# A four-layer graph network on one core: reordering a turn of the last layer's attention on TensorE, with outputs scaled one turn later

**Trace summary.** One profiled execution on the slowest core, in us unless ns is written; L12 is line 12 of the kernel. 1 busy time (PEld: TensorE's weight loads), 2 busy tenths in 40 slices (PEclk: granted clock), 3 DMA queues, 4 the chain that ended last, 5 costly groups with the idle time before them and its releaser, 6 DMA issues. The chain is left out here.

```text
span 1496.9 us, 27798 instructions
## 1 busy us (share of the span) xinstructions
PE 1414.8 (95%) x9561; PEld 1184.6 (79%) x9561; DVE 1073.8 (72%) x2017; ACT 976.4 (65%) x1826; POOL 467.0 (31%) x494
## 2 busy tenths in 40 slices
PE   4999969999999999999999999999998999999997
PEld 2766669888888888888888888888876888888886
DVE  3899989766666765666657667566658888887885
ACT  4888766555555655556556556565557887887875
POOL 2689868600000100100000001001015655655554
PEclk9999989999999999999999999999998999999998
DMA  9100000000000000000000000000000000000000
GB/s 304 36 0 0 0 1 1 1 1 1 0 1 0 0 0 0 0 0 0 0 0 0 0 0 0 0 0 1 0 1 8 27 23 21 21 28 21 21 25 32
DMA packets 23087, 21.63 MB, mean 14 GB/s; under 512 B 3329, under 2 KB 22145, under 8 KB 23041
## 3 DMA queue, kind: packets, MB, share of 16 engines
q1 hardware_dynamic: 23040, 21.05, 4.3%
HBM read 12.66 MB, written 8.39 MB: 14 GB/s over the span
## 5 line engine op out<-in xcount | busy, mean ns | idle before, releaser
L197 POOL TENSOR_TENSOR l_ve<-l_mv,eps 128x4 f32<-128x4 f32 x32 | 6.4, 200 | 789.3 <-DVE l_mv L189 789.2
L1526 POOL TENSOR_TENSOR l_logit<-l_logit,l_top 128x512 f32<-128x512 f32 x128 | 131.9, 1041 | 91.0 <-DVE l_top L1570 86.7
L1177 DVE TENSOR_TENSOR l_aT_lo<-l_pT,l_aT_hi 128x512 fp32r<-128x512 f32 x94 | 63.6, 690 | 130.8 <-ACT l_aT_hi L1092 130.8
L1565 DVE TENSOR_TENSOR l_logit<-l_pS,mask 128x512 f32<-128x512 f32 x128 | 84.8, 684 | 43.2 <-PE l_pS L1353 43.1
L1185 DVE TENSOR_TENSOR l_d<-l_hv,l_hT 128x1024 f32<-128x1024 f32 x48 | 58.9, 1228 | 77.2 <-ACT l_hv L1100 76.4
L1100 ACT ACTIVATE l_hv<-l_pH,bh 128x512 f32<-128x512 f32 x96 | 66.0, 688 | 71.2 <-PE l_pH L959 71.2
L1106 ACT ACTIVATE l_hT_hi<-l_hT 128x512 fp32r<-128x512 f32 x64 | 39.6, 634 | 103.2 <-DVE l_hT L1193 103.2
L1474 ACT ACTIVATE l_prob<-l_logit 128x512 f32<-128x512 f32 x128 | 80.8, 631 | 39.1 <-POOL l_logit L1526 36.5
L1092 ACT ACTIVATE l_aT_hi<-l_pT 128x512 fp32r<-128x512 f32 x94 | 54.2, 592 | 68.0 <-PE l_pT L999 68.0
L999 PEld LDWEIGHTS l_pT<-adjT,l_nat 128*128 128x128 f32 x752 | 90.4, 191 | 5.2
L1468 ACT ACTIVATE l_probT<-l_pT 128x512 f32<-128x512 f32 x128 | 69.7, 601 | 35.4 <-PE l_pT L1367 35.4
(11 more groups left out here) (259 smaller groups left out, 4564.4 us busy)
## 6 DMA issues: line engine op xcount, KB each, us to landing
x_stream<-in_x SPq DMA_DIRECT2D x16, 512.0 KB, 8.5
out<-x_stream SPq DMA_DIRECT2D x32, 256.0 KB, 2.1
l_raw_w<-in_L_gnn_w_w SPq DMA_DIRECT2D x3, 512.0 KB, 8.1
l_raw_u<-in_L_gnn_u_w SPq DMA_DIRECT2D x2, 256.0 KB, 8.6
a_bc<-in_L_gnn_a SPq DMA_DIRECT2D x1, 256.0 KB, 4.3
W<-in_L_gnn_W SPq DMA_DIRECT2D x1, 256.0 KB, 4.9
l_L_gnn_Wq<-in_L_gnn_Wq SPq DMA_DIRECT2D x1, 256.0 KB, 8.1
l_L_gnn_Wk<-in_L_gnn_Wk SPq DMA_DIRECT2D x1, 256.0 KB, 7.5
```

What stands on the lines that cost most here:

```text
L1177: dve.tensor_tensor(aT[1][:, k, :], pT[k][:], aT[0][:, k, :].bitcast(F32), ALU.subtract).then_inc(a_lo_ready, 1)
L1526: pool.tensor_tensor(logit[:, r], logit[:, r], bcast(top[:, r], N), ALU.subtract).then_inc(shifted, 1)
L1565: dve.tensor_tensor(logit[:, r], pS[r][:].rearrange("p (m n) -> p m n", n=N), bcast_mid(c.mask[:], M), ALU.add).then_inc(masked, 1)
```

**Old kernel.**

| what | value |
|---|---|
| median of 3 executions | 1498.84 us (1497.26 to 1498.95) |
| the profiled execution | 1498.63 us; span 1496.9 us |
| mean granted PE clock | 0.986 |
| PE busy | 1414.8 us (95%) |
| VectorE (DVE) busy | 1073.8 us (72%) |
| ScalarE (ACT) busy | 976.4 us (65%) |
| GpSimd (POOL) busy | 467.0 us (31%) |
| busy of 40.00 us, 1340 to 1380 us, in the last layer | PE 38.59, DVE 33.49, ACT 32.42, POOL 24.95 |

**Computes.**

```python
h = jnp.maximum(_layernorm(x), 0.0);  x = x + L0(h, adj)   # graph attention
h = jnp.maximum(_layernorm(x), 0.0);  x = x + L1(h, adj)   # graph convolution
h = jnp.maximum(_layernorm(x), 0.0);  x = x + L2(h, adj)   # gated graph network, 3 steps
h = jnp.maximum(_layernorm(x), 0.0);  x = x + L3(h, adj)   # the layer that the change touches
# L3, with x of shape (64, 128, 256), 8 heads of 32:
q = (x @ Wq + bq).reshape(b, n, H, HD)    # k and v alike
scores = einsum('bqhd,bkhd->bhqk', q, k) / sqrt(HD) + (1.0 - adj) * -1e9
attn = softmax(scores)
out = einsum('bhqk,bkhd->bqhd', attn, v).reshape(b, n, d)
return out @ Wo + bo
```

**Change tried.** The diff reorders the last layer alone. In a turn PE first transposes the reciprocal row sums of the turn before (`spread_totals(U - 1)`, moved from its end there), then transposes all four heads' probabilities in a row, into the banks pT[1], pW, pT[0], pT[1] (before: pT[0] and pT[1] in turn, two heads ahead of the scores and two behind them). Scores of U + 1 and the product with the values follow; then all fp32r products stand together: queries, outputs of U - 1, keys for e = 0; first half of the values, outputs of U - 1, second half for e = 1, and the token transposes at the end, which now go to pS[2] and pS[3]. Accordingly, ScalarE copies the spread sums and the scaled outputs of U - 1 in turn U, VectorE scales the outputs one turn later, and ScalarE's copies of queries, values, tokens and keys are interleaved with single exponentials. The number of matmuls, copies and other operations is the same.

```diff
--- before.py
+++ after.py
@@ -1270,6 +1270,7 @@
         pS = [bank(f"pS{r}") for r in range(HR)]
         pT = [bank(f"pT{k}") for k in range(2)]
         pO, pW = bank("pO"), bank("pW")
+        turned_banks = [pT[1], pW, pT[0], pT[1]]
...
@@ -1299,7 +1300,7 @@
 
         def token_banks(g):
 
-            return pT if isinstance(g, int) and g == 1 else [pS[2], pW]
+            return pT if isinstance(g, int) and g == 1 else pS[2:]
 
         @block.tensor
         def _(pe):
@@ -1308,31 +1309,32 @@
                 pe.wait_ge(normed, g * GB + GB)
                 banks = token_banks(g)
                 if banks is not pT:
-                    pe.wait_ge(masked, (2 * g - 2) * HR + 3)
-                    pe.wait_ge(x_ready, 2 * g - 3)
+                    pe.wait_ge(masked, (2 * g - 2) * HR + 4)
                 for k in range(C):
                     for b in range(GB):
                         last = pe.transpose(banks[k][:, b * N:b * N + N], xn[:, b, k * 128:k * 128 + 128], c.ident[:])
                     last.then_inc(t_ready, 1)
 
-            def queries_and_keys(g):
+            def queries(g):
 
                 pe.wait_ge(hT_hi_ready, g * C + C)
                 pe.wait_ge(hT_lo_ready, g * C + C)
                 for co in range(C):
                     pe.wait_ge(masked, (2 * g - 1) * HR + co + 1)
                     project_feature(pe, pS[co], c.wq, hT, co).then_inc(q_ready, 1)
+
+            def keys(g):
+
                 for co in range(C):
                     pe.wait_ge(masked, (2 * g - 1) * HR + co + 3)
                     project_feature(pe, pS[2 + co], c.wk, hT, co).then_inc(k_ready, 1)
 
-            def values(g):
-
-                for half in range(2):
-                    pe.wait_ge(masked, 2 * g * HR + half + 1)
-                    for b in (2 * half, 2 * half + 1):
-                        last = project_values(pe, pS[half], c.wv, hT, b)
-                    last.then_inc(v_ready, 1)
+            def values(g, half):
+
+                pe.wait_ge(masked, 2 * g * HR + half + 1)
+                for b in (2 * half, 2 * half + 1):
+                    last = project_values(pe, pS[half], c.wv, hT, b)
+                last.then_inc(v_ready, 1)
 
...
                 if e:
                     pe.wait_ge(v_taken, g * 2 + 2)
                     if exists(g + 1):
-                        pe.wait_ge(hT_hi_ready, (g + 1) * C + 1)
-                        pe.wait_ge(hT_lo_ready, (g + 1) * C + 1)
+                        pe.wait_ge(hT_hi_ready, (g + 1) * C + C)
+                        pe.wait_ge(hT_lo_ready, (g + 1) * C + C)
...
-            def probabilities(U, p, heads):
-
-                for r in heads:
+            def probabilities(U, p):
+
+                for r in range(HR):
                     pe.wait_ge(prob_ready, U * HR + r + 1)
                     if r == 0:
+                        need(pe, probT_ready, (U - 1) * HR + 4)
+                    elif r == 1:
+                        need(pe, x_ready, U - 1)
+                    elif r == 2:
                         need(pe, spread_ready, U)
                     else:
-                        need(pe, probT_ready, (U - 1) * HR + 4 if r == 1 else U * HR + r - 1)
+                        pe.wait_ge(probT_ready, U * HR + 1)
                     for m in range(M):
-                        last = pe.transpose(pT[r % 2][:, m * N:m * N + N], prob[p][:, r, m, :], c.ident[:])
+                        last = pe.transpose(turned_banks[r][:, m * N:m * N + N], prob[p][:, r, m, :], c.ident[:])
                     last.then_inc(pt_ready, 1)
 
...
@@ -1398,6 +1404,7 @@
             def spread_totals(U):
 
                 pe.wait_ge(wide_ready, U + 1)
+                pe.wait_ge(probT_ready, U * HR + 3)
...
@@ -1407,29 +1414,34 @@
             def turn(g, e):
                 U = 2 * g + e
                 nxt = coming(g, e)
-                probabilities(U, e, (0, 1))
+                later = not isinstance(g, int) or U > 0
+                if later:
+                    spread_totals(U - 1)
+                probabilities(U, e)
                 if nxt:
                     scores(*nxt)
-                probabilities(U, e, (2, 3))
-                if e == 0 and exists(g + 1):
-                    pe.wait_ge(hT_hi_ready, (g + 1) * C + C)
-                    pe.wait_ge(hT_lo_ready, (g + 1) * C + C)
-                if not isinstance(g, int) or U > 0:
+                attend(g, e)
+                if exists(g + 1):
+                    if e == 0:
+                        queries(g + 1)
+                    else:
+                        values(g + 1, 0)
+                if later:
                     project_outputs(U - 1)
-                attend(g, e)
-                spread_totals(U)
-                if e == 0 and exists(g + 1):
-                    queries_and_keys(g + 1)
-                elif exists(g + 1):
-                    values(g + 1)
-                    if exists(g + 2):
-                        turn_tokens(g + 2)
+                if exists(g + 1):
+                    if e == 0:
+                        keys(g + 1)
+                    else:
+                        values(g + 1, 1)
+                        if exists(g + 2):
+                            turn_tokens(g + 2)
 
             scores(0, 0)
             turn_tokens(1)
             pe.wait_ge(hT_hi_ready, 2 * C)
             pe.wait_ge(hT_lo_ready, 2 * C)
             over_turns(pe, turn)
+            spread_totals(2 * G - 1)
             project_outputs(2 * G - 1)
 
         @block.scalar
@@ -1447,15 +1459,13 @@
...
-            def take_queries(g):
-                for k in range(C):
-                    act.wait_ge(q_ready, g * C + k + 1)
-                    take_query(act, c, qT, pS[k], k).then_inc(qT_ready, 1)
-
-            def take_keys(g):
-                for k in range(C):
-                    act.wait_ge(k_ready, g * C + k + 1)
-                    take_key(act, c, kT, pS[2 + k], k).then_inc(kT_ready, 1)
+            def take_queries(g, k):
+                act.wait_ge(q_ready, g * C + k + 1)
+                take_query(act, c, qT, pS[k], k).then_inc(qT_ready, 1)
+
+            def take_keys(g, k):
+                act.wait_ge(k_ready, g * C + k + 1)
+                take_key(act, c, kT, pS[2 + k], k).then_inc(kT_ready, 1)
 
             def take_values(g, half):
                 act.wait_ge(v_ready, g * 2 + half + 1)
@@ -1465,7 +1475,7 @@
                 need(act, pv_ready, U)
                 for r in range(HR):
                     act.wait_ge(pt_ready, U * HR + r + 1)
-                    act.activation(probT[:, r, :], pT[r % 2][:], ACT.Copy).then_inc(probT_ready, 1)
+                    act.activation(probT[:, r, :], turned_banks[r][:], ACT.Copy).then_inc(probT_ready, 1)
 
...
@@ -1492,31 +1502,44 @@
             def turn(g, e):
                 U = 2 * g + e
                 nxt = coming(g, e)
+                later = not isinstance(g, int) or U > 0
+                if later:
+                    take_spread(U - 1)
                 take_probabilities(U)
+                if later:
+                    take_outputs(U - 1)
                 widen_totals(U)
                 if exists(g + 2):
-                    norm(g + 2, (2 * e, 2 * e + 1))
+                    norm(g + 2, (3,) if e else (0, 1, 2))
+                if exists(g + 1):
+                    if e == 0:
+                        take_queries(g + 1, 0)
+                    else:
+                        take_values(g + 1, 0)
                 if nxt:
-                    exponentials(U + 1, 1 - e, (0, 1))
-                take_spread(U)
+                    exponentials(U + 1, 1 - e, (0,))
+                if e == 0 and exists(g + 1):
+                    take_queries(g + 1, 1)
                 if nxt:
-                    exponentials(U + 1, 1 - e, (2, 3))
+                    exponentials(U + 1, 1 - e, (1,))
+                if e and exists(g + 1):
+                    take_values(g + 1, 1)
+                if nxt:
+                    exponentials(U + 1, 1 - e, (2,))
+                if e and exists(g + 2):
+                    take_tokens(g + 2)
+                if nxt:
+                    exponentials(U + 1, 1 - e, (3,))
                 if e == 0 and exists(g + 1):
-                    take_queries(g + 1)
-                elif exists(g + 1):
-                    take_values(g + 1, 0)
-                take_outputs(U)
-                if e == 0 and exists(g + 1):
-                    take_keys(g + 1)
-                elif exists(g + 1):
-                    take_values(g + 1, 1)
-                    if exists(g + 2):
-                        take_tokens(g + 2)
+                    take_keys(g + 1, 0)
+                    take_keys(g + 1, 1)
 
             norm(1, range(GB))
             take_tokens(1)
             exponentials(0, 0, range(HR))
             over_turns(act, turn)
+            take_spread(2 * G - 1)
+            take_outputs(2 * G - 1)
 
         @block.gpsimd
         def _(pool):
```

(16 more changed lines are left out.)

**Outcome.** About level: a run takes 0.38% more time than it did.

The changed kernel takes 1502.44 us (median of 20 executions; 1496.97 us for the kernel before in the same series). The ratio is 1.0038, 95% interval 1.0027 to 1.0049: slower by 0.4%, above the range of the prediction. Span of the profiled execution: 1498.8 us, mean granted PE clock 0.983.

A forecast was written before the change was run, and what follows sets the result against it. PE was taken as the last layer's bottleneck (busy 38.59 of 40 us); 1.7 us per group won, less waits of 1.2 and 0.1 to 0.2, left 0.3 to 0.5, some 7 us over 15 groups: 1492 us, range 1484 to 1501.

The forecast's parts named there:

- PE's one regular wait: Last layer, once per group: the scores wait for VectorE's low part of the tokens, 1.38 us each, which the change can win.
- one pair of type switches per turn: Around the output products on PE: one pair of fp32/fp32r switches saved, 0.17 us per turn, 0.34 per group.
- 1.7 us a group: Last layer's loop: the wait for the tokens' low part and the switches together, about 1.7 us per group to win.
- ScalarE's queue in the turn after the token transposes: PE waits there for copies behind the last exponential and both token copies, about 1.2 us per group lost.
- the other turn: The group's turn that does not follow the token transposes: PE waits 0.1 to 0.2 us for ScalarE's copies.
- its 7 us: Last layer: 0.3 to 0.5 us per group remain as gain, over 15 groups some 7 us.
- The end of the kernel keeps its length: End of the kernel: its length was to stay the same, with no gain or loss counted.
- The rival: ScalarE's queue holds PE over 1 us in both turns: 0.5 us lost per group, 1506 us; chance of slower 0.16.

**Why the prediction was wrong.**

**Main cause.** The change puts off by one turn the spread transposes (those of the reciprocal row sums), ScalarE's copy of them and VectorE's scaling of the outputs. Once per group, in the turn after the token transposes, the scaling then stands at the end of VectorE's work on the tokens and the row sums, and PE's product of probabilities and values waits for it: from the start of the token transposes to that product it is 5.88 us, where PE's own work takes 4.17 (token transposes 0.87, the rest 3.30). With the spread transposes, their copy and the scaling put back in their own turn, and the rest of the change kept, the kernel took 1495.69 us, ratio 0.9989 (0.9979 to 0.9999) of the kernel before, where the change had 1502.44 us and 1.0038 (1.0027 to 1.0049); a group in the loop fell from 23.06 to 22.56 us, against 22.81 us before the change, and the layer in the trace from 384.94 to 377.04 us, against 377.02.

**The gains were read rightly.** PE's one regular wait, 1.38 us a group for the tokens' low part, went. So did one pair of type switches per turn: the first output product holds PE for 0.12 us, as the following ones do, not 0.20. The forecast was 1.7 us a group. By the starts of PE's rows it was 1.8: without the 2.07 us that PE lost (below) a group would take 20.98 us instead of 23.05, and it took 22.81 before.

**The cost in the loop was mis-sized, because one engine was left out.** The forecast gave 1.2 us to ScalarE's queue in the turn after the token transposes and 0.1 to 0.2 us to the other turn. From the spread transposes to the product with the values the first takes 5.01 us, where four spread transposes (0.44), four heads (four times 0.44) and the scores (1.10) make 3.30: 1.71 us lost. The other takes 3.66 us (1345.10 to 1348.76): 0.36 lost. Together 2.07 us, against the forecast's 1.3 to 1.4 and the 1.8 gained. ScalarE was traced about rightly: the third head waits 1.09 us for the spread copy, sixth in an unbroken queue, and by itself this queue would have cost 1.4 us (an estimate: 1359.73 us for the product in place of 1360.02). What was not traced is VectorE: the scaling, now first in the next turn, still follows the tokens' low parts, the last two row sums and the reciprocal of the turn before in VectorE's order, and the product with the values needs the bank that it reads. It ends 0.3 us behind ScalarE's chain. So of the 0.7 us a group that the forecast lacked, about 0.2 are ScalarE's queue, 0.3 VectorE and 0.2 the other turn. The forecast's own terms left 0.3 to 0.4 us a group, 5 to 6 us; its 7 us took the upper end of 0.3 to 0.5.

**VectorE's chain decides.** With the spread transposes and their copy put back and the scaling alone left in the next turn, ScalarE's copy of the spread sums no longer held PE, yet from the token transposes to the product it was 5.88 us as before, and a group took 23.51 us; with the scaling moved back too, 22.56. With only ScalarE's order changed, so that the token copies came 1.0 us later, the product with the values came 1.0 us later and a group took 24.07 us. So an earlier copy of the spread sums does not help while the scaling stands behind the tokens. VectorE's chain also has a pause of 0.45 us at the start of the loop's body, just ahead of the scaling. In the first turn behind the loop the pause is absent, the product starts 0.29 us earlier, and the group takes 22.77 us, level with the 22.81 us of before. The kernel before and the one without the delay show no such drop there (22.81 and 22.56 us).

**"The end of the kernel keeps its length" was wrong.** The forecast put this term at nothing and gave no reason. From the product of turn 30 to the end it is 25.04 us instead of 20.46. The output products of turn 30 moved behind the product of turn 31, and stand between it and the spread transposes that the last outputs need: those start 4.07 us after that product (1484.30 to 1488.37 us), 1.01 us before the change (1486.20 to 1487.21). Of these 3.1 us the output products take 2.2, and 0.85 are the lower clock: the product itself held PE for 1.87 us instead of 1.01. The last twelve output products take 2.9 us instead of 2.0, again at the lower clock; the remaining 0.7 us lie ahead of the product of turn 31. So in these two places some 1.75 us of the 4.6 are the clock's. With the spread transposes ahead of those products the layer was 2.4 us shorter, 0.85 of it because the product of turn 31 ran at the full clock in that execution; with the scores of turns 0 and 30 back in their old place as well, 3.3 us of the 7.9 by which it had grown. The end kept 2.5 us then (22.94 against 20.46). Where the line is drawn also counts: the twelve output products of turn 29 (1.5 us) now come after the product of turn 30, so that the end holds three sets of them instead of two and the loop one less; counted alike, the loop grew by some 4.5 us and the end by some 3.1 (an estimate).

**The gain that remains without the delay is small.** With the delay undone the loop is 4.0 us shorter than before (336.96 against 341.01 us), of a possible 1.7 us a group, some 25 us. The four transposes in a row need three banks for four heads: PE waits 0.25 us for pW, which the output products also use, and 0.66 us for pT[1], which the last head shares with the first and which ScalarE empties late. The start and the end give 4.1 us back (start 15.91 against 15.55, end 24.17 against 20.46 us, with the same shift of the line), so the layer is level at 377.0 us.

**The rival** of the prediction, slower with 1506 us if ScalarE's queue held PE over 1 us in both turns, had the right sign with another mechanism: the other turn lost only 0.36 us.

**What to carry to other kernels.**

When work is put off to the next turn, follow each of its consumers through the in-order queue of the engine that does it: it then stands behind everything that this engine still has to do for the turn before, here 3.9 us of VectorE's time from the tokens' low parts to the end of the scaling (1355.97 to 1359.88 us), the pause at the start of the loop's body included. Where two engines' chains end close together, sum both before giving the wait to one. A deeper pipeline is paid for at its end: write out the last turn's order by itself.

**What the runs showed of the hardware.**

- In the last 25.1 us the granted PE clock was 0.71 after the change and 0.84 before it, where from 1340 to 1360 us, in the loop, it was 1.00 in both. The stretch after the change (its window, its length, busy us of PE, weight loads, VectorE, ScalarE and GpSimd, the clock, DMA share and GB/s):

```profile
1473.70:1498.80 25.10, 14.38 (x132) 11.96 (x124) 10.77 (x18) 8.22 (x15) 7.93 (x7) 0.71 0.10 32
```

  And lines of PE's timeline in it:

```profile
1480.68 0.94 PE L1373 MATMUL l_pW<-ident,l_prob 128*128 128x128 f32 x4 [2.35 <-DVE x_stream L1630]
...
1484.30 1.93 PE L1399 MATMUL l_pO<-l_probT,v 128*32 128x128 f32 x32 [0.73 <-issue]
1486.17 0.57 PE L1384 MATMUL l_pW<-wo_hi,l_oT_hi 128*128 128x256 f32 x1
```

  PE had waited 2.35 us for a bank. The four transposes behind the wait held it for 0.94 us, where the loop has 0.44, and then the product with the values for 1.87 us, where the loop has 1.02: the lower of the two levels, 1.2 instead of 2.4 GHz. But with only the order of the last turn changed, the same waits, 2.35 and 0.73 us, stood ahead of the same rows, the transposes held PE for 0.94 us, and the product for 1.02 us, at the full level. So a wait at the end of a layer can be paid twice, but how long the lower level lasts differed between two executions with the same waits, by 0.85 us at this product alone. The Trainium skill, TensorE: Matmul & The Clock Gate, section Why this matters for your kernels, asks that long idle gaps between bursts of matmuls be avoided, as the clock drops after them. The traces agree in direction, with 0.71 and 0.84 in the last 25.1 us, where PE waits up to 3.5 us, and 1.00 from 1340 to 1360 us, where its longest wait is 1.1 us after the change.

- Between VectorE's reciprocal (ends at 1358.73 us) and the scaling (1359.19) lie 0.45 us in which nothing that the trace shows is waited for. It is there once per group, at the start of the loop's body. It belongs to the loop's next round, and not to the scaling: behind the loop, in turns written out by themselves, the scaling follows the reciprocal without it (1450.76 and 1451.11 us), and so it does at the second turn of the loop's body, with the same code, where the spread transposes and their copy were put back and the scaling alone came a turn later (1445.24 and 1445.42 us). Whether the branch itself takes the time is not shown. The Trainium skill, Advanced Engine Details and Errata, section Control Flow Timing, gives some 108 ns for a compare-and-branch; by that page (an estimate) the branch alone would be a quarter of the pause, and no run here shows the branch by itself.

- The unchanged layers in front took 1113.90 to 1119.95 us over the seven traces, a spread of 6 us, as large as the effect. Differences of 2 or 3 us were legible only within the layer.
